# W_in's low part on GpSimd, another order of the first loads, and weight pieces placed one by one

**Profiler page.** How to read it: one execution, slowest core, us unless ns; L and a number is a source line. 1 busy time by engine, 2 the same in 40 slices (tenths; PEclk the granted TensorE clock), 3 DMA queues, 4 the chain that set the end, 5 groups by cost and what they waited for, 6 DMA issues and landing times.

```text
span 577.5 us, 10630 instructions
## 1 busy us (share of the span) xinstructions
PE 526.7 (91%) x3318; PEld 468.2 (81%) x3318; DVE 504.7 (87%) x1185; ACT 349.6 (61%) x788; POOL 275.1 (48%) x373
## 2 busy tenths in 40 slices
PE   1667778999999999999999999999999999999885
PEld 1455568879988898989988898889888998899774
DVE  5889897999799988998799979999899879888873
ACT  4367657755696448755785558745865577345331
POOL 1255535634465346634564345633763426644641
PEclk9976999999999999999999999999999999999997
DMA  7120210100000100010000100010000000000000
GB/s 277 54 80 20 73 38 1 46 2 8 12 20 19 56 19 19 19 54 13 20 10 19 56 20 19 19 56 20 19 10 18 21 10 20 20 27 11 20 11 27
DMA packets 16232, 18.55 MB, mean 32 GB/s; under 512 B 1584, under 2 KB 15536, under 8 KB 15920
## 3 DMA queue, kind: packets, MB, share of 16 engines
q1 hardware_dynamic: 16176, 17.87, 9.6%
HBM read 13.67 MB, written 4.19 MB: 31 GB/s over the span
## 4 chain that ended last, share of the span: by engine, by line
PE 75%; DVE 11%; issue 7%; ACT 6%; POOL 1%; ACTq 0%; DVEq 0%; POOLq 0%
PE ffn L481 18%; PE proj L392 13%; PE ffn L503 12%; PE tr L464 8%; PE proj L406 5%; PE y L448 4%; PE tr L456 2%; PE tr L488 2%; PE tr L423 2%; DVE u L1004 2%; PE tr L432 1%; PE tr L434 1%; PE tr L470 1%; ACT hq_hi L818 1%; PE y L450 1%
## 5 line engine op out<-in xcount | busy, mean ns | idle before, releaser
L1437 POOL TENSOR_TENSOR xq_sum<-xq_sum,xq_neg 128x256 f32<-128x256 f32 x44 | 36.6, 831 | 149.4 <-DVE xq_sum L1162 84.8
L812 ACT ACTIVATE sg<-ffn 128x256 f32<-128x256 f32 (+1 forms) x96 | 34.4, 359 | 89.4 <-PE ffn L481 89.2
L1431 POOL TENSOR_TENSOR hq_nrm<-hq_src,hq_inv 128x704 f32<-128x704 f32 x34 | 50.4, 1483 | 48.2 <-DVE hq_inv L1140 48.2
L1004 DVE SCALAR_TENSOR_TENSOR u<-proj,prm,u 128x511 f32<-128x511 f32 (+2 forms) x96 | 70.5, 734 | 2.1 <-ACT u L670 1.6
L1437 POOL TENSOR_TENSOR hq_sum<-hq_sum,hq_neg 128x704 f32<-128x704 f32 x34 | 48.0, 1411 | 35.6 <-DVE hq_sum L1162 35.6
L481 PE MATMUL ffn<-wgu_hi,xq_hi 128*128 128x512 f32 (+1 forms) x192 | 62.0, 404 | 0.8 <-DVE wd_lo L1190 0.8
L464 PE MATMUL tr<-wout_t,yg 128*128 128x256 f32 x256 | 61.0, 381 | 0.0
L392 PE MATMUL proj<-xn_hi,win_hi 128*128 128x512 f32 x128 | 45.4, 437 | 13.9 <-DVE u L1004 4.9
L481 PE MATMUL ffn<-wgu_hi,xq_lo 128*128 128x512 f32 (+1 forms) x192 | 56.5, 375 | 0.0
L481 PE MATMUL ffn<-wgu_lo,xq_hi 128*128 128x512 f32 (+1 forms) x192 | 56.4, 375 | 0.0
L464 PEld LDWEIGHTS tr<-wout_t,yg 128*128 128x128 f32 x256 | 46.2, 190 | 5.0
(11 more groups left out here) (167 smaller groups left out, 1540.8 us busy)
## 6 DMA issues: line engine op xcount, KB each, us to landing
xf<-in_x SPq DMA_DIRECT2D x8, 512.0 KB, 3.7
xr<-in_x SPq DMA_DIRECT2D x32, 128.0 KB, 2.1
out<-xr SPq DMA_DIRECT2D x32, 128.0 KB, 1.7
xq_src<-in_w_gu SPq DMA_DIRECT2D x12, 128.0 KB, 2.0
cst<-in_consts SPq DMA_DIRECT2D x1, 1176.0 KB, 6.4
u<-in_w_in_t SPq DMA_DIRECT2D x1, 1024.0 KB, 8.4
hq_src<-in_w_down SPq DMA_DIRECT2D x2, 352.0 KB, 5.8
wout_t<-in_w_out_t SPq DMA_DIRECT2D x1, 512.0 KB, 9.4
```

Source lines behind the costliest of these rows:

```text
L812: act.activation(sg[:, 256 * g:256 * g + GW[g]], ffn_b[g % 2][:, 0:GW[g]], ACT.Silu).then_inc(sg_set[g].sem, 1)
L1004: dve.scalar_tensor_tensor(dst, proj_b[b][:, 0:TILE - i], param("conv_w")[:, k:k + 1], dst, ALU.mult, ALU.add).then_inc(conv[m].sem, 1)
L1431: pool.tensor_tensor(qnrm[q][:], qsrc[q][:], qinv[q][:].unsqueeze(2).broadcast_to([P, QSH[q], BLK]), ALU.mult).then_inc(q_norm[q].sem, 1)
L1437: pool.tensor_tensor(qsum[q][:], qsum[q][:], qneg[q][:].unsqueeze(2).broadcast_to([P, QSH[q], BLK]), ALU.mult).then_inc(q_done[q].sem, 1)
```

**Old kernel.**

| | before |
|---|---|
| time, median of 3 runs | 579.95 us (579.47 to 581.39) |
| time of the profiled execution | 579.32 us |
| span of the profiled execution | 577.5 us |
| TensorE matmul busy | 526.7 us (91%) |
| VectorE busy | 504.7 us (87%) |
| ScalarE busy | 349.6 us (61%) |
| GpSimd busy | 275.1 us (48%) |
| mean granted TensorE clock | 0.975 |

**Computes.**

```python
xz = x @ W_in.T                                    # 256 -> 1024
xi, z = jnp.split(xz, 2, axis=-1)
xc = conv1d(xi, conv_w) + conv_b                   # depthwise, 4 taps
u = silu(xc)
Bm, Cm = jnp.split(u @ W_x.T, 2, axis=-1)          # 16 states each
delta = softplus(u @ W_dt.T + b_dt)
dA, dB = exp(delta * A), delta * Bm
h = dA_t[:, None, :] * h + u_t[:, :, None] * dB_t[:, None, :]    # scan over 1024 steps
y = einsum('ben,bn->be', h, c_t) + u * D
x = x + (y * silu(z)) @ W_out.T
...
def fp4_linear(x, w):
    xq, wq = fp4_quant_dequant(x), fp4_quant_dequant(w)
    return jnp.einsum('bsk,nk->bsn', xq, wq)
h = silu(fp4_linear(x, w_gate)) * fp4_linear(x, w_up)            # 256 -> 704
x = x + fp4_linear(h, w_down)
```

**Change tried.** The constants are loaded in two parts: the identity ahead of W_in, and the other ones that are used behind the first weight pieces. `win_lo` is computed by GpSimd in slot -16, and `win_hi` by ScalarE in slot -16, ahead of x's normalisation. Each of the 14 weight pieces gets its own slot and place in every engine's `step`, where before they went two to a slot by rule. The start of each engine's `step` is turned round the cycle, so that many lags differ by one; the cyclic order of the tile and chunk operations stays as it was but for small moves (`tile_stats`, a mask of c, the store).

```diff
-            sp.dma_start(cst[:], consts).then_inc(consts_in.sem, 16)
+            sp.dma_start(ident, consts[:, 0:P]).then_inc(ident_in.sem, 16)
             sp.dma_start(win_raw, w_in_t).then_inc(win_in.sem, 16)
             sp.dma_start(qsrc["x"][:], w_gu_v[0]).then_inc(wx_in.sem, 16)
             sp.dma_start(qsrc["h"][:], w_down_v[0]).then_inc(wh_in.sem, 16)
+            sp.dma_start(cst[:, P:NLOAD], consts[:, P:NLOAD]).then_inc(consts_in.sem, 16)
...
 # TensorE, step
-                if (i := gu_piece(s, -13, 0)):
-                    transpose_gu(i, (0, 0, 0, 0, 0, 0, 0, 0, 0, 1, 1, 1)[i.n])
...
+                if s == -14:
+                    transpose_gu(Piece(0), 0)
...
                 if (t := tile(s, -14)):
                     free_t(t.n, xn_lo_set[0])
                     project(t, 0, 0, True, x_ps[0])
...
+                if s == -14:
+                    transpose_gu(Piece(1), 0)
+                if s == -13:
+                    transpose_gu(Piece(2), 0)
...
-            pe.wait_ge(*consts_in.done(0))
+            pe.wait_ge(*ident_in.done(0))
...
 # ScalarE, step
-                if s == -14:
-                    split_win()
...
+                if s == -16:
+                    split_win()
...
 # VectorE
-            def split_win():
-                dve.wait_ge(*win_split.done(0, 1))
-                dve.tensor_tensor(win_lo[:], win_raw, win_hi[:], ALU.subtract).then_inc(win_split.sem, 1)
...
-                if (i := gu_piece(s, -14, 0)):
-                    round_up("x", i.n)
...
+                if s == -16:
+                    w_scales("x", 0)
...
+                if s == -15:
+                    w_scales("x", 1)
...
+                if s == -15:
+                    round_off("x", 0)
...
 # GpSimd
+            def split_win():
+
+                pool.wait_ge(*win_split.done(0, 1))
+                pool.tensor_tensor(win_lo[:], win_raw, win_hi[:], ALU.subtract).then_inc(win_split.sem, 1)
...
+                if s == -16:
+                    normalise("x", 0)
...
+                if s == -15:
+                    make_columns()
+                if s == -15:
+                    rescale("x", 0)
...
+                if s == -16:
+                    split_win()
...
+                if s == -15:
+                    normalise("x", 1)
```

More of the change, by code:

```diff
@@ L338, in step @@
             def step(s):
-                if (i := gu_piece(s, 1, 1)) and i.n:
-                    load_gu(i)
-                if (t := tile(s, -3)) and t.n:
+                if s == 1:
+                    load_gu(Piece(4))
+                if s == 2:
+                    load_gu(Piece(7))
+                if s == 6:
+                    load_down(Piece(1))
+                if s == 6:
+                    load_gu(Piece(9))
+                if s == -7:
+                    load_gu(Piece(1))
+                if s == 2:
+                    load_gu(Piece(8))
+                if (k := chunk(s, 12)):
+                    store(k)
+                if s == 6:
+                    load_gu(Piece(10))
+                if s == 6:
+                    load_gu(Piece(11))
+                if s == 1:
+                    load_gu(Piece(5))
+                if s == 0:
+                    load_gu(Piece(2))
+                if s == 1:
+                    load_gu(Piece(6))
+                if (t := tile(s, -4)) and t.n:
                     load_tile(t)
-                if (k := chunk(s, 2)):
+                if (k := chunk(s, 5)):
                     load_chunk(k)
[L345 to L350, removed]
+                if s == 0:
+                    load_gu(Piece(3))
             for s in range(FIRST_SLOT, LAST_SLOT):
@@ L604, in step @@
                     project(t, 1, 1, False, x_ps[1])
[L605 to L610, removed]
+                if (t := tile(s, -11)):
+                    free_t(t.n, da_set)
+                    spread_rows(t, c_rep, c_rep_set, 1, c_ps)
                 if (k := chunk(s, -5)):
@@ new lines, in step @@
+                if s == -12:
+                    transpose_gu(Piece(4), 0)
+                if (k := chunk(s, -11)):
+                    free(s, (h_set, -10), (hq_set, -5), (xq_set, -7), (ut_set, -10))
+                    chunk_transpose(k)
+                if (t := tile(s, -14)):
+                    free_t(t.n, conv[0])
+                    project(t, 2, 0, False, x_ps[2])
+                if (t := tile(s, -15)):
+                    free_t(t.n - 1, gz_set[3])
+                    transpose_x(t, 1)
@@ new lines, in step @@
+                if s == -11:
+                    transpose_gu(Piece(7), 0)
+                if (t := tile(s, -12)):
+                    project_bc(t, 3, 0)
+                if (k := chunk(s, -10)):
+                    free(s, (hq_set, -5), (m_set, -10), (x1_set, -9))
+                    chunk_out(k)
+                if (k := chunk(s, -8)):
+                    free(s, (ut_set, -11), (h_set, -10), (hq_set, -5), (xq_set, -7))
+                    transpose_xq(k)
+            pe.wait_ge(*ident_in.done(0))
@@ L918, in step @@
                     gate_z(t, 2, 0)
-                if (i := gu_piece(s, -13, 0)):
-                    negate("x", i.n)
+                if (t := tile(s, -13)):
+                    keep_tail(t, 1, 1)
+                if s == -9:
+                    negate("h", 1)
+                if (t := tile(s, -10)):
+                    weigh_u(t, 3)
+                if s == -8:
+                    gu_high(Piece(10))
+                if s == -8:
+                    magnitude("x", 11)
+                if (k := chunk(s, -8)):
+                    chunk_norm(k)
@@ new lines, in step @@
+                if (k := chunk(s, -5)):
+                    magnitude("h", WH + k.n)
+                if s == -9:
+                    copy_down(Piece(0))
+                if (t := tile(s, -11)):
+                    gate_z(t, 1, 1)
+                if (k := chunk(s, -9)):
+                    copy_state(k)
+                if s == -13:
+                    gu_high(Piece(0))
+                if s == -8:
+                    magnitude("h", 1)
+                if (t := tile(s, -10)):
+                    gate_z(t, 3, 1)
@@ new lines, in step @@
+                if s == -13:
+                    gu_high(Piece(1))
+                if (t := tile(s, -13)):
+                    keep_tail(t, 2, 0)
+                if s == -16:
+                    split_win()
+                if s == -9:
+                    magnitude("x", 10)
+                if (k := chunk(s, -10)):
+                    copy_ut(k)
+                if s == -9:
+                    negate("x", 10)
+                if (k := chunk(s, -6)):
+                    gate(k, 2)
+                if (t := tile(s, -13)):
+                    conv_tap(t, 2, 0)
@@ L959, in step @@
                 if (t := tile(s, -11)):
-                    soft_abs(t)
+                    soft_one(t)
+                if s == -11:
+                    gu_high(Piece(4))
+                if (t := tile(s, -11)):
+                    soft_log(t)
+                if s == -12:
+                    negate("h", 0)
+                if (t := tile(s, -12)):
+                    silu_u(t, 2)
+                if s == -10:
+                    negate("x", 8)
+                if s == -12:
+                    make_bias()
@@ new lines, in step @@
+                if (t := tile(s, -12)):
+                    silu_u(t, 0)
+                if (k := chunk(s, -7)):
+                    xq_high(k)
+                if s == -14:
+                    negate("x", 1)
+                if s == -10:
+                    magnitude("x", 8)
+                if s == -13:
+                    magnitude("h", 0)
+                if (t := tile(s, -10)):
+                    weigh_u(t, 1)
+                if s == -11:
+                    negate("x", 6)
+                if s == -13:
+                    magnitude("x", 3)
@@ new lines, in step @@
+                if s == -14:
+                    magnitude("x", 1)
+                if s == -10:
+                    gu_high(Piece(7))
+                if (t := tile(s, -10)):
+                    weigh_u(t, 0)
+                if s == -6:
+                    copy_down(Piece(1))
+                if s == -13:
+                    negate("x", 3)
+                if s == -13:
+                    gu_high(Piece(2))
+                if s == -11:
+                    magnitude("x", 6)
+                if (t := tile(s, -11)):
+                    repeat_d(t)
@@ new lines, in step @@
+                if s == -12:
+                    negate("x", 4)
+                if (t := tile(s, -10)):
+                    q0_high(t)
+                if (t := tile(s, -11)):
+                    repeat_c(t, 0)
+                if (t := tile(s, -14)):
+                    keep_tail(t, 0, 0)
+                if (t := tile(s, -12)):
+                    silu_u(t, 1)
+                if (t := tile(s, -12)):
+                    gate_z(t, 0, 0)
+                if s == -12:
```

(159 more changed lines are left out.)

486 lines of the change are left out of this document (203 added, 283 removed).

**After the run.** The kernel now needs 1.2% more time.

The changed kernel takes 586.47 us (median of 4 runs, 585.61 to 588.76), the kernel before in the same comparison 579.71 us (579.33 to 581.39): a ratio of 1.0117, 95% interval 1.0082 to 1.0152. It is slower, by 6.8 us. The profiled execution took 586.29 us, its span is 584.5 us (577.5 before); TensorE's matmuls are busy 530.6 us, VectorE 515.8, ScalarE 353.1, GpSimd 278.9.

The account below looks back on a forecast made before the run. The prediction took VectorE and waits between engines to bound the first 90 us. VectorE's 2.29 us of split plus an estimated 2 us of piece work, 4 us in all, gave 576.0 us, range 570.5 to 580.5.

Parts of the forecast that it names:

- VectorE freed of 2.29 us of split and 2 us of piece work: 4 us in all: VectorE's queue in the opening: W_in's low part leaves, piece work fills idle time, gaining 4 us in all.
- what the opening loses arrives at the end nearly whole: From the first 90 us to the kernel's end: gain or loss there should reach the end nearly whole.
- The steady order barely changes: Order of operations behind the opening: claimed almost unchanged, with no gain or loss of its own given.
- W_in lands some 3 us sooner: W_in's load in the opening: 576 KB issued ahead instead of 1,688 KB, so landing some 3 us sooner.
- GpSimd's split: W_in's low part on GpSimd in the opening: estimated 5.0 us, ending at about 14 to 15 us.
- The way to a slower time that I named: Opening: GpSimd's split longer or later, piece 0 ahead of projection, tile 0 2 to 3 us late; 582.5 us; slower 0.15.

**Why the prediction was wrong.**

I foretold 576.0 us, 4 us faster; the change made the kernel 6.8 us slower (586.47 against 579.71).

**The main cause, which the prediction put at nothing by not looking for it, is where weight pieces 8 and 9 stand (two of the 12, counted from 0).** Placed singly, they come in four engines' queues ahead of the first chunk's scan. TensorE's first scan product stands behind piece 8's transpose, and piece 8, through GpSimd's and VectorE's queues, behind piece 9, whose load is issued behind 992 KB of other loads (512 KB of x's next tile, 128 KB of a chunk of x, 352 KB of a w_down piece). The product started at 66.07 us instead of 60.11, after TensorE had waited 1.78 us for piece 8 and run its last projections ahead of it at a lower granted clock (1.05 us for a pair of passes, 0.62 before); 2.94 of these 5.96 us were already lost when those projections began. A version of the changed kernel with the split back on VectorE and two operations back at their old neighbours took 586.29 us, a ratio of 1.0096. Moving just the two pieces in it (load earlier, work in the order 8 then 9, transpose behind the product) took the ratio to 1.0024 (1.0004 to 1.0044) and the product to 59.20 us. That is 4.2 us of the loss, give or take 2.0, shown on the chip. Which of the three moves did it was not taken apart.

**"VectorE freed of 2.29 us of split and 2 us of piece work: 4 us in all" was the step that failed as a sum.** I took VectorE's 9.37 busy us of 10, from 20 to 30 us, as the bound of the whole opening. But moving the split alone from VectorE to GpSimd in the kernel before gave a ratio of 1.0002 (0.9967 to 1.0037), and moving it back in the changed kernel lost nothing (1.0090, 1.0057 to 1.0123, against 1.0117 with it on GpSimd). The term of 2.29 us was worth nothing that can be measured; the 2 us of piece work were not tested alone. Around chunk 0 the order of the queues decided when TensorE got work, not the sum of VectorE's work. From 60 to 70 us VectorE was less busy after the change (8.36 us against 9.72) and TensorE still waited. That what the opening loses arrives at the end nearly whole was borne out in size: 5.96 us at the first scan product, 6.89 at the 29th chunk's.

**"The steady order barely changes" was wrong in a small part.** The change also swapped two GpSimd products and put a small VectorE product (16x64) behind a scan, so that VectorE's `z_lo` scan and this product run beside GpSimd products. In its first occurrence the scan took 2.27 us instead of 1.21, and the small product 1.28 to 1.30 instead of 0.21 in six of eight tiles. From 150 to 500 us VectorE was busy 323.79 us instead of 317.66 with the same 735 operations, and the lateness grew from 4.55 to 6.89 us between the 9th and the 29th chunk. With these operations back at their old neighbours it grew by 0.9 us. But it also grew by 1.5 us with the changed opening and the whole old steady order, where the small product took 0.21 us from the third tile on, so what makes it grow is not shown. By times the whole new steady order behind the old opening costs 1.0044 (1.0013 to 1.0075), some 2.6 us; putting the old neighbours back, with the split back on VectorE in both, left the ratio where it was (1.0096 against 1.0090).

The Trainium skill, "SBUF — State Buffer", section "Who interferes with whom", says that a VectorE instruction with two SBUF inputs contends with a GpSimd instruction that reads SBUF, that the port pair they share is an exclusive lock, and that with at most one SBUF input there is no contention outside the two-port modes. The trace agrees: the scan of two SBUF tensors stands still beside GpSimd's `qq` (2.27 us, ending 1.08 after it), while `c_lo<-proj,cst`, with one operand in PSUM, keeps its 0.68 us beside GpSimd's `kk`. The rounding of piece 0, which reads two SBUF tensors as well, took 2.58 us beside the split on GpSimd and 0.42 with the split back on VectorE, a cost of moving the split that I had not counted.

**"W_in lands some 3 us sooner" was mis-sized.** I counted the kilobytes issued ahead of it. It landed 7.8 us after its issue instead of 8.4, a gain of 0.6 us, and its high part started at 9.98 us instead of 10.77.

**GpSimd's split: the duration was near, the end was not.** Estimated 5.0 us, measured 4.53 (VectorE's was 2.29); it ended at 16.50 us, not at 14 to 15, since its high part started 0.8 us earlier and not some 3. The Trainium skill, "GPSIMD Engine Reference", section "3.1 Elementwise — side-by-side cycle accounting", gives 4497 ns against 2293 ns for a two-input operation of 2048 fp32 elements; both traces agree with it.

**The way to a slower time that I named was not shown to be the one that happened.** I feared that GpSimd's split and piece 0 ahead of the projection would make all of tile 0, the first 512 rows, 2 to 3 us late. The first projection was late as feared, 19.30 us against 16.44. But with the first projection put back to 16.43 us the kernel took 588.58 us (ratio 1.0115): the first scan product was 5.8 us late all the same. That run does not clear the rest of tile 0, whose second projection was late again behind the transpose of weight piece 1 (21.84 us against 19.13).

**What stays open.** The 4.2 us leave a ratio of 1.0024 with the split on VectorE, the old neighbours and the two pieces moved. What makes up this last 1.4 us was not taken apart, nor the 1.2 us between that version without the move (1.0096) and the whole change (1.0117), which the intervals do not separate. Tile 0's late projections and the new steady order are candidates. The two pieces were moved only in the version with the old neighbours and the split on VectorE, not in the changed kernel itself.

**What to carry to other kernels.**

When one-time work shares in-order queues with the main stream, ask for each place which main-stream operation stands behind it and what the one-time work waits for: here a load stood, four queues away, in front of a product that did not need it. A busy share of 94% in an opening window (9.37 us of 10 here) does not make an engine the bound; take one operation away on its own before counting its duration as gain. And when two operations change neighbours on VectorE and GpSimd, look whether both have two SBUF inputs.

**What the runs showed of the hardware.**

**A GpSimd operation can be held off by a whole series on VectorE.** VectorE and GpSimd in the kernel before:

```profile
51.20 4.38 POOL L1418 TENSOR_TENSOR kk<-kk,db 128x512 f32<-128x512 f32 x1
51.72 0.21 DVE L1084 TENSOR_TENSOR q0f<-cst 16x64 f32<-16x64 f32 x1
51.85 0.41 DVE L1158 SCALAR_TENSOR_TENSOR xq_sum<-xq_abs,xq_nrm 128x256 f32<-128x256 f32 x1
52.19 1.21 DVE L1077 TENSOR_TENSOR_SCAN z_lo<-da_b,c_lo 128x512 f32<-128x512 f32 x1
53.32 1.19 DVE L1077 TENSOR_TENSOR_SCAN z_hi<-da_b,c_hi 128x512 f32<-128x512 f32 x1
54.44 1.43 DVE L1162 SCALAR_TENSOR_TENSOR xq_sum<-xq_abs,xq_sum 128x256 f32<-128x256 f32 x1
```

GpSimd's `kk`, 1.29 us elsewhere, starts at 51.20 and ends at 55.58 us, 1.07 after the end of the `z_hi` scan (54.51): four two-input operations of VectorE in a row went ahead of it. Then the next one, started at 54.44, waits for it and takes 1.43 us instead of 0.42. So the price of such a neighbour is not bounded by one instruction of the other engine.

**TensorE's granted clock falls at varying times in the opening.** The 32 small products `proj<-wbc_t,u` of tile 0 took 1.07 and 2.78 us in the profiled execution of the kernel before, where the window from 35 to 40 us shows a clock of 1.00, and 1.92 and 5.19 us with the same opening in the run with the changed steady order, where it shows 0.55, near the lower of its two levels (1.2 of 2.4 GHz). TensorE had stood idle for 0.60 us ahead of them in the first case and for 2.03 in the second. That alone moved everything behind by 3.8 us in that execution, as much as the effect under study, so that one profile of the opening is no measure of an edit there; the kernel before itself ran from 578.51 to 585.08 us, its longest runs (584 and up) at a mean clock of 0.970 to 0.974.
